# Moving the normalising step of three layernorms from VectorE to GpSimd, behind GpSimd's own reciprocal root

## The chip, the cores and the metric

One Trainium2 chip (trn2), eight cores, one program on all of them with no traffic between them. The time is device microseconds of the slowest core. Engines are named PE (TensorE), DVE (VectorE), ACT (ScalarE), POOL (GpSimd) and SP (SyncE, which issues the DMAs).

## What is computed

A macaron block: a mixture-of-experts layer, causal attention, and the same mixture-of-experts layer again, each behind a layernorm and with a residual. Only what matters here is shown.

```python
def _layernorm(x, axis=-1, eps=1e-05):
    m = jnp.mean(x, axis=axis, keepdims=True)
    v = jnp.var(x, axis=axis, keepdims=True)
    return (x - m) / jnp.sqrt(v + eps)
...
    # attention: q, k, v from x; causal softmax; then a layernorm of out + v, gamma, beta, Wfc, bfc
    out = _layer_norm(out + v, gamma, beta)
...
    # experts: 8, top 2 of a softmax gate; every expert is computed and weighed
    for e in range(E):
        h = jnp.einsum('btd,hd->bth', x, W1[e]) + b1[e]
        a, b = jnp.split(h, 2, axis=-1)
        g = a * jax.nn.sigmoid(b)
        eo = jnp.einsum('bth,dh->btd', g, Wo) + bo
        out = out + eo * comb[..., e:e + 1]
...
x = x + 0.5 * ffn(_layernorm(x))
x = x + attn(_layernorm(x))
x = x + 0.5 * ffn(_layernorm(x))        # x: 4 x 1024 x 128, float32
```

## The kernel before

Two cores share one of the four batches. A core holds all 8 tiles (128 rows each) of its batch for the keys and values, and owns 4 of them for the output. The first expert layer runs over 8 tiles (rows 0 to 7 of the program), the second over the 4 own tiles (rows 8 to 11); so there are 12 rows times 8 experts, 96 **beats**. A beat is one row and one expert: PE makes `h` (128x512) with three matmuls, high and low parts of the float32 operands (L778 to L780); ACT takes the sigmoid of one half into `gate` (L752); DVE multiplies the other half by `gate`, with or without the row's weight of that expert, into `gated` (L1115, L1121). The four banks of `h` form a ring: beat b waits for the `gated` of beat b - 4. POOL adds up the `gated` of a row's experts (`sums`, L603, `tile_sums`, L615, both with two inputs in SBUF), and what is summed goes through a transpose (`gT`) and the down product (`dn`).

The order on every engine is written out by hand. `BEATS` lists the beats (the first: experts 0 to 2 of rows 0 and 1, then each further expert of rows 0 and 1 with a beat of row 2). Tables `PE_STAGES`, `ACT_STAGES`, `DVE_STAGES` and `POOL_STAGES` say, for each beat, which other steps an engine takes behind it; -1 is the time ahead of beat 0. An engine takes its steps strictly in this order, and semaphores make it wait for the others.

Layernorms come in three families: `f` (ahead of both expert layers, 12 tiles in the 7 groups of `NORM_GROUPS`, the first three of 2, 2 and 4 tiles, the rest of one tile), `a` (ahead of attention, 8 tiles in the 5 groups of `KEY_GROUPS`) and `y` (behind attention, 4 tiles, one at a time). Each group goes through five steps: `*_stat` and `*_mean` on DVE (bn_stats, bn_aggr: L988, L993); `*_rs` on POOL (variance plus epsilon, L564, then the power -1/2, L566); `*_norm` on DVE (L997, one tensor_scalar for each tile, which subtracts the mean and multiplies by the root, both as one number for each partition); and a transpose on PE (`xT` L788, `aT` L836, `yT` L895). The normalised rows are `xn`, `xa` and `yn`; the last two lie in the memory of `w1_raw` and show as `w_raw` in the trace. `x` shows as `ident_x`, the prepared high and low parts of the expert weights as `w_h` (ACT, L667) and `w_l` (DVE, L953, for experts 0 to 4, POOL, L590, for 5 to 7), and the `sub` that comes ahead of them on POOL (experts 1 to 7) as L584 and on DVE (expert 0) as L978.

Of the kernel before, what the change touches and what calls it, by code (L numbers as in the profile page):

```python
# [1282 lines left out]
```

## Time and profile before

| | |
|---|---|
| time, median of 3 runs | 148.66 us (148.21 to 149.15) |
| the profiled execution: span of its slowest core | 146.4 us |
| spans of the eight cores | 143.5 to 146.4 us |
| busy: PE, DVE, ACT, POOL | 118.6, 108.4, 86.4, 76.4 us |
| share of the chain that ended last: PE, issue, DVE, ACT | 40%, 21%, 17%, 12% |

The profile is of one execution, and its own time is known only by this span. The median of the runs is 2.3 us above it, which is what lies ahead of the first and behind the last instruction. The profile's busy time is a sum over engines that overlap; the chain says which of them the end waited for.

### The profile page before, as it was taken

Reading aid. Unit: us, or ns where it says so; the run is one execution under the profiler, and the core shown is the slowest. Engines: PE = TensorE matmul, PEld = TensorE weight load, DVE = VectorE, ACT = ScalarE, POOL = GpSimd, SP = SyncE. Lnnn points to the kernel's source line nnn. Section 1 sums busy time; section 2 is a strip of 40 time slices with the busy share of each in tenths; the row PEclk is TensorE's granted clock in tenths of the full one; section 3 lists DMA queues with packets and bytes.
Section 4 is the critical chain, followed back from the end, with each engine's and each line's share of the span. In section 5 each row is a group of like instructions: output and inputs, shape, how many; then the busy total and the mean of one; then the engine's idle time right before and its main releaser. Section 6 shows DMA issues by size and latency. Waiting matters only on the chain.

```text
span 146.4 us, 2901 instructions; the slowest of 8 cores (143.5 to 146.4 us)
## 1 busy us (share of the span) xinstructions
PE 118.6 (81%) x542; PEld 88.7 (61%) x542; DVE 108.4 (74%) x373; ACT 86.4 (59%) x225; POOL 76.4 (52%) x101
## 2 busy tenths in 40 slices
PE   5759839999696879998959598965996798979744
PEld 2258627886484448876728474843764686568443
DVE  0268997699799989978574696953895299998941
ACT  4033544787776444424959635399568987678420
POOL 3236872464189991579354446650222167867900
PEclk9999985799999999999999999999999999999968
DMA  4999970000000000000000000000000000000011
GB/s 84 197 302 323 318 265 1 2 4 0 0 4 0 0 0 0 7 2 0 0 0 0 4 0 0 0 2 0 4 2 0 2 0 2 0 4 4 0 36 36
DMA packets 2321, 5.89 MB, mean 40 GB/s; under 512 B 256, under 2 KB 1024, under 8 KB 2304
## 3 DMA queue, kind: packets, MB, share of 16 engines
q1 hardware_dynamic: 2304, 5.71, 13.5%
q8 instruction: 5, 0.08, 0.2%
q14 instruction: 12, 0.10, 0.2%
HBM read 5.45 MB, written 0.26 MB: 39 GB/s over the span
## 4 chain that ended last, share of the span: by engine, by line
PE 40%; issue 21%; DVE 17%; ACT 12%; DMA 5%; POOL 2%; DVEq 1%; SPq 1%; ACTq 0%; POOLq 0%
PE h L778 10%; PE h L779 8%; PE h L780 8%; DMA w_raw<-w 5%; ACT gate L752 5%; DVE gated L1121 3%; DVE w_l L953 2%; ACT L752 2%; PE bank_S L888 2%; PE bank_S L818 1%; DVE gated L1115 1%; ACT L745 1%; ACT w_raw L745 1%; DVE g_sum L1151 1%; DVE chosen L1058 1%
## 5 line engine op out<-in xcount | busy, mean ns | idle before, releaser
L778 PE MATMUL h<-w_h,xT_h 128*128 128x512 f32 x96 | 43.3, 451 | 6.4 <-DVE gated L1121 2.9
L752 ACT ACTIVATE gate<-h 128x256 f32<-128x256 f32 x96 | 35.4, 382 | 17.6 <-PE h L780 17.0
L615 POOL TENSOR_TENSOR gated<-gated 128x512 f32<-128x512 f32 x27 | 34.6, 1284 | 12.8 <-ACT gated L724 6.1
L779 PE MATMUL h<-w_l,xT_h 128*128 128x512 f32 x96 | 39.1, 407 | 0.0
L780 PE MATMUL h<-w_h,xT_l 128*128 128x512 f32 x96 | 38.9, 405 | 0.0
L1121 DVE SCALAR_TENSOR_TENSOR gated<-h,comb,gate 128x256 f32<-128x256 f32 x56 | 25.4, 471 | 6.2 <-ACT gate L752 5.9
L778 PEld LDWEIGHTS h<-w_h,xT_h 128*128 128x128 f32 x96 | 19.0, 198 | 12.5 <-issue 9.8
L780 PEld LDWEIGHTS h<-w_h,xT_l 128*128 128x128 f32 x96 | 18.8, 196 | 4.6
L779 PEld LDWEIGHTS h<-w_l,xT_h 128*128 128x128 f32 x96 | 18.9, 197 | 2.2
L1115 DVE TENSOR_TENSOR gated<-h,gate 128x256 f32<-128x256 f32 x40 | 16.1, 415 | 4.6 <-ACT gate L752 4.6
L724 ACT ACTIVATE gated<-gated,comb 128x256 f32<-128x256 f32 x34 | 16.5, 504 | 3.8 <-DVE comb_sum L1105 3.6
L584 POOL TENSOR_TENSOR w_raw<-w_raw 128x512 f32<-128x512 f32 x7 | 8.8, 1277 | 4.5 <-DMA w_raw<-w 4.5
L603 POOL TENSOR_TENSOR gated<-gated 128x1024 f32<-128x1024 f32 x3 | 7.3, 2426 | 6.1 <-ACT gated L724 5.9
L564 POOL TENSOR_TENSOR f_var_eps<-f_mean_var,ln_eps 128x1 f32<-128x1 f32 (+2 forms) x7 | 1.6, 234 | 13.1 <-DVE f_mean_var L993 13.1
L667 ACT ACTIVATE w_h<-w_raw 128x512 fp32r<-128x512 f32 x8 | 5.0, 626 | 5.4 <-DVE w_raw L978 3.4
L564 POOL TENSOR_TENSOR a_var_eps<-a_mean_var,ln_eps 128x2 f32<-128x2 f32 (+1 forms) x5 | 1.1, 223 | 13.0 <-DVE a_mean_var L993 13.0
L745 ACT ACT_TABLE_LOAD x5 | 6.4, 1283 | 1.3 <-DVE neg_max L1201 1.3
L988 DVE BATCH_NORM_STATS2 f_stats<-ident_x 128x6 f32<-128x128 f32 x12 | 3.0, 282 | 4.0 <-DMA ident_x<-x 3.9
L997 DVE TENSOR_SCALAR w_raw<-ident_x,a_mean_var,a_rstd 128x128 f32<-128x128 f32 x8 | 5.1, 672 | 1.0 <-POOL a_rstd L566 0.9
L953 DVE TENSOR_TENSOR w_l<-w_raw,w_h 128x512 fp32r<-128x512 f32 x5 | 4.9, 985 | 1.3 <-ACT w_h L667 1.3
L997 DVE TENSOR_SCALAR xn<-ident_x,f_mean_var,f_rstd 128x127 f32<-128x127 f32 x12 | 5.6, 499 | 0.3 <-POOL f_rstd L566 0.2
L590 POOL TENSOR_TENSOR w_l<-w_raw,w_h 128x512 fp32r<-128x512 f32 x3 | 3.9, 1289 | 3.5 <-ACT w_h L667 3.5
(200 smaller groups left out, 221.0 us busy)
## 6 DMA issues: line engine op xcount, KB each, us to landing
w_raw<-w SPq DMA_DIRECT2D x8, 512.0 KB, 10.2
params_rows<-params SPq DMA_DIRECT2D x1, 641.0 KB, 15.2
ident_x<-x SPq DMA_DIRECT2D x1, 256.0 KB, 13.6
out<-ident_x SPq DMA_DIRECT2D x4, 64.0 KB, 1.6
...
```

Source lines behind the costliest of these rows:

```text
L584: pool.tensor_tensor(w1_raw[:, e, 0, :], w1_raw[:, e, 0, :], w1_raw[:, e, 1, :], ALU.subtract)\
L615: ins = pool.tensor_tensor(g[:, 0:2, :], g[:, 0:2, :], g[:, e:e + 2, :], ALU.add)
L724: act.activation(gated[:, r % G_RING, e, :], gated[:, r % G_RING, e, :], ACT.Copy, scale=comb[:, r, e:e + 1])\
L745: act.activation(probs[:, j, 4 * c * P:4 * c * P + w], bank[BANK["sc", j, c]][:, 0:w], ACT.Exp, bias=neg_max[:, j:j + 1], accum_out=row_su ...
L752: act.activation(gate[:, b % RING, :], h_bank[b % RING][:, H:2 * H], ACT.Sigmoid).then_inc(gate_done, 1)
L778: pe.matmul(dst, a_h, b_h, start=True, stop=False)
L779: pe.matmul(dst, a_h, b_l, start=False, stop=False)
L780: return pe.matmul(dst, a_l, b_h, start=False, stop=True)
L953: dve.tensor_tensor(w1_l[:, e, :], w1_raw[:, e, 0, :], w1_h[:, e, :].bitcast(F32), ALU.subtract)\
L997: return dve.tensor_scalar(dst, src, mv[:, t, 0:1], rstd[:, t:t + 1], ALU.subtract, ALU.mult)
L1115: dve.tensor_tensor(gated[:, r % G_RING, e, :], h_bank[b % RING][:, 0:H], gate[:, b % RING, :], ALU.mult)\
L1121: dve.scalar_tensor_tensor(out=gated[:, r % G_RING, e, :], in0=h_bank[b % RING][:, 0:H], scalar=comb[:, r, e:e + 1], in1=gate[:, b % RING, :],
```

## The change

POOL takes the normalising step as well. The three steps `f_rs`, `a_rs` and `y_rs` become `f_norm`, `a_norm` and `y_norm` at the same places of `POOL_STAGES`; behind the power, POOL waits for its own result and runs the tensor_scalars of the group. From `DVE_STAGES` the 16 `*_norm` entries are gone, 24 instructions in all. The semaphores `f_rs`, `a_rs` and `y_rs` are gone, and `f_xn`, `a_xn`, `y_xn` are raised by POOL. No other step changes its place.

```diff
 DVE_STAGES = {
-    -1: "f_stat 0, wg_sub, f_mean 0, sub 0, wgl, f_norm 0, wl 0, xT 0, ...",
+    -1: "f_stat 0, wg_sub, f_mean 0, sub 0, wgl, wl 0, xT 0, ...",
-    1: "f_norm 1, choose 0, w0 0",
+    1: "choose 0, w0 0",
 POOL_STAGES = {
-    -1: "f_rs 0, sub 1, sub 2, sub 3, f_rs 1, sub 4, sub 5, sub 6, sub 7, wl 5, wl 6, f_rs 2, wl 7",
+    -1: "f_norm 0, sub 1, sub 2, sub 3, f_norm 1, sub 4, sub 5, sub 6, sub 7, wl 5, wl 6, f_norm 2, wl 7",
...
-            def rstd(mv, var, result, lo, hi, done):
+            def rstd(mv, var, result, lo, hi, *name):
                 chain.step(pool.tensor_tensor(var[:, lo:hi], mv[:, lo:hi, 1], ln_eps[:, 0:hi - lo], ALU.add), "var")
                 chain.after("var")
-                pool.tensor_tensor(result[:, lo:hi], var[:, lo:hi], minus_half[:, 0:hi - lo], ALU.pow).then_inc(done, 1)
+                chain.step(pool.tensor_tensor(result[:, lo:hi], var[:, lo:hi], minus_half[:, 0:hi - lo], ALU.pow), *name)
+                chain.after(*name)
+
+            def normalise(dst, src, mv, rstd, t):
+                return pool.tensor_scalar(dst, src, mv[:, t, 0:1], rstd[:, t:t + 1], ALU.subtract, ALU.mult)
...
+            def f_normalise(g):
+                lo, hi = NORM_GROUPS[g]
                 pool.wait_ge(f_stat, g + 1)
+                rstd(f_mv, f_var, f_rstd, lo, hi, "f_rstd", g)
+                for r in range(lo, hi):
+                    last = normalise(xn[:, r, 0:D - 1], x[:, tile_of(r), 0:D - 1], f_mv, f_rstd, r)
+                last.then_inc(f_xn, 1)
...
-            def f_normalise(g):
-                lo, hi = NORM_GROUPS[g]
-                dve.wait_ge(f_rs, g + 1)
-                if g == 0:
-                    dve.wait_ge(ones_done, 1 + E)
-                for r in range(lo, hi):
-                    last = normalise(xn[:, r, 0:D - 1], x[:, tile_of(r), 0:D - 1], f_mv, f_rstd, r)
-                last.then_inc(f_xn, 1)
```

`a_normalise` and `y_normalise` move in the same way.

The order on DVE from the `gated` of beat 0 to that of beat 3, before:

```order
L1115 TENSOR_TENSOR gated<-h,gate 128x256
L1051 TENSOR_TENSOR is_first<-expert_no,top_at 128x16
L1051 TENSOR_TENSOR is_second<-expert_no,top_at 128x16
L1115 TENSOR_TENSOR gated<-h,gate 128x256
L997 TENSOR_SCALAR xn<-ident_x,f_mean_var,f_rstd 128x127 x2
L1058 TENSOR_TENSOR chosen<-is_first,is_second 128x16
L1065 RECIPROCAL neg_inv<-sig_neg 128x16
L1115 TENSOR_TENSOR gated<-h,gate 128x256
L953 TENSOR_TENSOR w_l<-w_raw,w_h 128x512
L1115 TENSOR_TENSOR gated<-h,gate 128x256
```

and now:

```order
L1100 TENSOR_TENSOR gated<-h,gate 128x256
L1036 TENSOR_TENSOR is_first<-expert_no,top_at 128x16
L1036 TENSOR_TENSOR is_second<-expert_no,top_at 128x16
L1100 TENSOR_TENSOR gated<-h,gate 128x256
L1043 TENSOR_TENSOR chosen<-is_first,is_second 128x16
L1050 RECIPROCAL neg_inv<-sig_neg 128x16
L1100 TENSOR_TENSOR gated<-h,gate 128x256
L951 TENSOR_TENSOR w_l<-w_raw,w_h 128x512
L1100 TENSOR_TENSOR gated<-h,gate 128x256
```

`w_l` here is that of expert 3, for which beat 6 waits; the two tensor_scalars of group f 1 no longer stand ahead of it.

The order on POOL ahead of beat 0, from the `sub` of experts 1 to 3 (`w_raw<-w_raw`) to the last `w_l`, before:

```order
L584 TENSOR_TENSOR w_raw<-w_raw 128x512 x3
L564 TENSOR_TENSOR f_var_eps<-f_mean_var,ln_eps 128x2
L566 TENSOR_TENSOR f_rstd<-f_var_eps,minus_half 128x2
L584 TENSOR_TENSOR w_raw<-w_raw 128x512 x4
L590 TENSOR_TENSOR w_l<-w_raw,w_h 128x512 x2
L564 TENSOR_TENSOR f_var_eps<-f_mean_var,ln_eps 128x4
L566 TENSOR_TENSOR f_rstd<-f_var_eps,minus_half 128x4
L590 TENSOR_TENSOR w_l<-w_raw,w_h 128x512
```

and now:

```order
L582 TENSOR_TENSOR w_raw<-w_raw 128x512 x3
L550 TENSOR_TENSOR f_var_eps<-f_mean_var,ln_eps 128x2
L552 TENSOR_TENSOR f_rstd<-f_var_eps,minus_half 128x2
L556 TENSOR_SCALAR xn<-ident_x,f_mean_var,f_rstd 128x127 x2
L582 TENSOR_TENSOR w_raw<-w_raw 128x512 x4
L588 TENSOR_TENSOR w_l<-w_raw,w_h 128x512 x2
L550 TENSOR_TENSOR f_var_eps<-f_mean_var,ln_eps 128x4
L552 TENSOR_TENSOR f_rstd<-f_var_eps,minus_half 128x4
L556 TENSOR_SCALAR xn<-ident_x,f_mean_var,f_rstd 128x127 x4
L588 TENSOR_TENSOR w_l<-w_raw,w_h 128x512
```

The four `sub` of experts 4 to 7 and everything behind them stand two normalising instructions later, the last `w_l` (expert 7) six.

POOL at the first `y` group (`w_raw<-ident_x,params_rows` is `add_bfc`), before:

```order
L643 TENSOR_TENSOR w_raw<-ident_x,params_rows 128x128
L564 TENSOR_TENSOR y_var_eps<-y_mean_var,ln_eps 128x1
L566 TENSOR_TENSOR y_rstd<-y_var_eps,minus_half 128x1
L643 TENSOR_TENSOR w_raw<-ident_x,params_rows 128x128
L615 TENSOR_TENSOR gated<-gated 128x512
```

and now:

```order
L641 TENSOR_TENSOR w_raw<-ident_x,params_rows 128x128
L550 TENSOR_TENSOR y_var_eps<-y_mean_var,ln_eps 128x1
L552 TENSOR_TENSOR y_rstd<-y_var_eps,minus_half 128x1
L556 TENSOR_SCALAR w_raw<-w_raw,y_mean_var,y_rstd 128x128
L641 TENSOR_TENSOR w_raw<-ident_x,params_rows 128x128
L613 TENSOR_TENSOR gated<-gated 128x512
```

The step that stood on DVE behind the `gated` of beat 54 and `fin 5` now stands right behind the root.

## Rows read from the trace of the kernel before

**Rows 1.** Spans of the cores and their granted TensorE clock: the slowest and the fastest.
```profile
core 4: 146.4 us, clock 0.965
...
core 6: 143.5 us, clock 1.000
```
**Rows 2.** Two stages of core 4: length, PE, PEld, DVE, ACT, POOL busy, then granted clock.
```profile
22.00:37.00 15.00, 14.57 (x55) 11.35 (x55) 12.71 (x55) 10.04 (x27) 7.18 (x6) 0.81 0.01 2
37.00:60.00 23.00, 19.31 (x91) 14.64 (x92) 20.91 (x66) 13.33 (x41) 14.10 (x11) 1.00 0.00 1
```
**Rows 3.** The normalising line on core 4: durations, shortest, median, longest.
```profile
L997 DVE TENSOR_SCALAR xn<-ident_x,f_mean_var,f_rstd x12: 335/341/1298, 8.1 to 125.6; 128x127 f32<-128x127 f32 x12
L997 DVE TENSOR_SCALAR w_raw<-ident_x,a_mean_var,a_rstd x8: 333/342/1236, 61.3 to 105.1; 128x128 f32<-128x128 f32 x8
```
**Rows 4.** Core 4, DVE in order of time: start, duration, what.
```profile
16.36 2.45 DVE L997 TENSOR_SCALAR xn<-ident_x,f_mean_var,f_rstd 128x127 f32<-128x127 f32 x2 [0.17 <-POOL f_rstd L566]
18.74 1.27 DVE L1058 TENSOR_TENSOR chosen<-is_first,is_second 128x16 f32<-128x16 f32 x1
...
20.37 1.38 DVE L953 TENSOR_TENSOR w_l<-w_raw,w_h 128x512 fp32r<-128x512 f32 x1
...
32.40 1.10 DVE L997 TENSOR_SCALAR xn<-ident_x,f_mean_var,f_rstd 128x127 f32<-128x127 f32 x4
```
**Rows 5.** The same stretch on POOL.
```profile
15.56 0.70 POOL L566 TENSOR_TENSOR f_rstd<-f_var_eps,minus_half 128x2 f32<-128x2 f32 x1
16.23 4.97 POOL L584 TENSOR_TENSOR w_raw<-w_raw 128x512 f32<-128x512 f32 x4
...
31.14 1.29 POOL L590 TENSOR_TENSOR w_l<-w_raw,w_h 128x512 fp32r<-128x512 f32 x1
```
**Rows 6.** The same stretch on PE; the bracket is idle time and its releaser.
```profile
19.07 0.41 PE L788 MATMUL bank_T<-ident_x,xn 128*128 128x128 f32 x2 [1.24 <-DVE xn L997]
...
21.90 0.77 PE L778 MATMUL h<-w_h,xT_h 128*128 128x512 f32 x1 [1.71 <-DVE w_l L953]
...
37.82 0.47 PE L778 MATMUL h<-w_h,xT_h 128*128 128x512 f32 x1 [1.24 <-DVE gated L1115]
```
**Rows 7.** One stage, columns as in rows 2: core 4, then core 6.
```profile
22.00:28.00 6.00, 6.00 (x17) 4.89 (x18) 4.42 (x23) 3.11 (x7) 2.56 (x2) 0.53 0.00 1
...
22.00:28.00 6.00, 5.93 (x28) 4.88 (x29) 6.00 (x34) 4.79 (x15) 2.57 (x2) 1.00 0.01 1
```
**Rows 8.** Core 6, PE: the beat that answers to 37.82 on core 4.
```profile
35.32 0.47 PE L778 MATMUL h<-w_h,xT_h 128*128 128x512 f32 x1 [1.27 <-DVE gated L1121]
```
**Rows 9.** POOL by line and shape, core 4: busy us, mean ns.
```profile
L628 POOL TENSOR_TENSOR g_sum<-gated 128x256 f32<-128x256 f32 x5 | 3.7, 734 | 0.8 <-POOL gated L615 0.6
...
L643 POOL TENSOR_TENSOR w_raw<-ident_x,params_rows 128x128 f32<-128x128 f32 x4 | 2.0, 504 | 0.0
...
L648 POOL MEMSET xn<- 128x12 f32 x1 | 0.1, 118 | 0.0
```
**Rows 10.** Core 4, the first y group: POOL, DVE, PE.
```profile
79.19 0.56 POOL L566 TENSOR_TENSOR y_rstd<-y_var_eps,minus_half 128x1 f32<-128x1 f32 x1
...
81.42 0.48 DVE L1121 SCALAR_TENSOR_TENSOR gated<-h,comb,gate 128x256 f32<-128x256 f32 x1 [2.41 <-ACT gate L752]
...
82.60 0.30 PE L895 MATMUL bank_T<-ident_x,w_raw 128*128 128x128 f32 x1 [1.52 <-DVE w_raw L997]
...
83.22 0.48 PE L778 MATMUL h<-w_h,xT_h 128*128 128x512 f32 x1
```
**Rows 11.** Core 4, the third a group (DVE) and second y group (POOL, PE).
```profile
84.39 1.49 DVE L997 TENSOR_SCALAR w_raw<-ident_x,a_mean_var,a_rstd 128x128 f32<-128x128 f32 x2 [0.53 <-POOL a_rstd L566]
...
89.46 0.56 POOL L566 TENSOR_TENSOR y_rstd<-y_var_eps,minus_half 128x1 f32<-128x1 f32 x1
...
91.59 0.30 PE L895 MATMUL bank_G<-ident_x,w_raw 128*128 128x128 f32 x1 [0.77 <-DVE w_raw L997]
```
**Rows 12.** Core 4, the last y group: DVE.
```profile
120.08 1.24 DVE L997 TENSOR_SCALAR w_raw<-w_raw,y_mean_var,y_rstd 128x128 f32<-128x128 f32 x1 [0.21 <-POOL y_rstd L566]
```

More of the change, by code:

```diff
@@ L249 @@
 DVE_STAGES = {
-    -1: "f_stat 0, wg_sub, f_mean 0, sub 0, wgl, f_norm 0, wl 0, xT 0, wl 1, lg 0, top 0, f_stat 1, below 0, f_mean 1, wl 2",
+    -1: "f_stat 0, wg_sub, f_mean 0, sub 0, wgl, wl 0, xT 0, wl 1, lg 0, top 0, f_stat 1, below 0, f_mean 1, wl 2",
     0: "places 0",
-    1: "f_norm 1, choose 0, w0 0",
+    1: "choose 0, w0 0",
     2: "wl 3",
@@ L332 @@
     29: "tile_sums 3 4",
-    31: "tile_sums 3 6, a_rs 0",
+    31: "tile_sums 3 6, a_norm 0",
     35: "tile_sums 4 2",
     37: "tile_sums 4 4",
-    39: "tile_sums 4 6, a_rs 1",
+    39: "tile_sums 4 6, a_norm 1",
     43: "tile_sums 5 2",
@@ L339 @@
     47: "tile_sums 5 6",
-    51: "tile_sums 6 2, add_bfc 0, y_rs 0, add_bfc 1",
-    53: "tile_sums 6 4, a_rs 2",
-    55: "tile_sums 6 6, f_rs 3, y_rs 1",
+    51: "tile_sums 6 2, add_bfc 0, y_norm 0, add_bfc 1",
+    53: "tile_sums 6 4, a_norm 2",
+    55: "tile_sums 6 6, f_norm 3, y_norm 1",
     59: "tile_sums 7 2",
     61: "tile_sums 7 4",
-    63: "tile_sums 7 6, a_rs 3, f_rs 4, add_bfc 2, a_rs 4, y_rs 2, f_rs 5",
-    67: "tile_sums 8 2, y_rs 3",
+    63: "tile_sums 7 6, a_norm 3, f_norm 4, add_bfc 2, a_norm 4, y_norm 2, f_norm 5",
+    67: "tile_sums 8 2, y_norm 3",
     69: "tile_sums 8 4, add_bfc 3",
-    71: "tile_sums 8 6, g_total 8, f_rs 6, resid 8",
+    71: "tile_sums 8 6, g_total 8, f_norm 6, resid 8",
     75: "tile_sums 9 2",
@@ L651, in _ @@
             pool.wait_ge(setup_pool, 3)
-            stages = {"f_rs": f_rstd_of, "a_rs": a_rstd_of, "y_rs": y_rstd_of, "sub": sub, "wl": w_low, "sums": sums,
+            stages = {"f_norm": f_normalise, "a_norm": a_normalise, "y_norm": y_normalise, "sub": sub, "wl": w_low, "sums": sums,
                       "tile_sums": tile_sums, "g_total": g_total, "resid": residual, "add_bfc": add_bfc}
@@ L994, in mean_variance @@
                 last.then_inc(done, 1)
-            def normalise(dst, src, mv, rstd, t):
-                return dve.tensor_scalar(dst, src, mv[:, t, 0:1], rstd[:, t:t + 1], ALU.subtract, ALU.mult)
             def f_statistics(g):
@@ L1179, in a_mean @@
                 mean_variance(a_stats, a_mv, *KEY_GROUPS[a], a_stat, "a", a)
-            def a_normalise(a):
-                lo, hi = KEY_GROUPS[a]
-                dve.wait_ge(a_rs, a + 1)
-                for t in range(lo, hi):
-                    last = normalise(xa[:, t, :], x[:, t, :], a_mv, a_rstd, t)
-                last.then_inc(a_xn, 1)
             def maximum(j, c):
@@ L1246, in _ @@
                       "bfc": bfc, "sub": sub, "wg_sub": wg_minus, "f_stat": f_statistics,
-                      "f_mean": f_mean, "f_norm": f_normalise, "top": top_two, "below": below, "places": places,
+                      "f_mean": f_mean, "top": top_two, "below": below, "places": places,
                       "choose": choose, "w0": weigh_0, "w1": weigh_1, "w2": weigh_2, "w3": weigh_3, "w4": weigh_4,
                       "w5": weigh_5, "w6": weigh_6, "fin": finish, "a_stat": a_statistics, "a_mean": a_mean,
-                      "a_norm": a_normalise, "max": maximum, "both": both_max, "total": total, "inv": invert,
+                      "max": maximum, "both": both_max, "total": total, "inv": invert,
                       "rows": rows, "last": last_pair, "g_total": g_total, "resid": residual,
-                      "y_stat": y_statistics, "y_mean": y_mean, "y_norm": y_normalise, "x2": add_fc}
+                      "y_stat": y_statistics, "y_mean": y_mean, "x2": add_fc}
             run_stages(DVE_STAGES, -1, stages)
```

31 lines of the change are left out of this document (15 added, 16 removed), and 19 rows, old and new, of the table DVE_STAGES.

## The prediction

> **What bounds the kernel now.** I read the cores first, then the stages, then for each normalising step the idle time on PE that ends with it. Cores: the slowest spans 146.4 us and the fastest 143.5 us, and the fastest is the one whose TensorE clock never fell [rows 1]. Stages: no engine is the bound all along. From 22 to 37 us PE is busy for 14.57 of 15.00 us, but at a granted clock of 0.81; from 37 to 60 us DVE is busy for 20.91 of 23.00 us [rows 2]. Where the clock holds, DVE fills the earlier stage too: core 6 shows 6.00 of 6.00 us on DVE between 22 and 28 us, where core 4, at 0.53 of the clock, shows 4.42 [rows 7]. So for the first 60 us DVE's own work and what delays it set the pace, and what DVE doesn't have to do comes off the time.
>
> The normalising line is short when nothing is in its way (335 ns) and up to 1298 ns long otherwise [rows 3]. At 16.36 us two of them take 2.45 us, while POOL runs four instructions of 1.24 us back to back; the next two-input instruction on DVE, `chosen`, takes 1.27 us for 16 elements, and `w_l` of expert 3 takes 1.38 us [rows 4, 5]. Each ends with one of POOL's. DVE waits for POOL to leave SBUF, and only the normalising work among these can be taken off DVE.
>
> By the Trainium skill (SBUF — State Buffer, Who interferes with whom), GpSimd and a DVE instruction that uses both ports, or has two SBUF inputs, lock each other out for a whole instruction. The trace agrees, as the 1298 ns against 335 ns show.
>
> **What the change removes, adds and moves.** Removed: 24 tensor_scalars from DVE, and the hand-over from POOL to DVE. Added on POOL: 24 tensor_scalars and, behind each root, a wait for its own result. That wait I take as 0.1 us, since the hand-over it replaces costs the same: the root that starts at 15.56 us and lasts 0.70 us is followed by DVE at 16.36 us [rows 4, 5]. No DMA and no other step moves, and POOL waits for nothing that it did not wait for before. What is queued on POOL behind the new instructions is the `sub` of experts 4 to 7, `w_l` of 5 to 7, and `tile_sums`.
>
> **The price of one on POOL (c)** is not in the trace. From below: a memset of 12 elements takes 118 ns [rows 9]. From above: an instruction of two inputs and 256 elements, which is two passes over 128, takes 734 ns; a subtract and a multiply done one after the other would cost twice the 504 ns of an add of 128 elements, 1.0 us [rows 9]. I take 0.5 us, the row of the same size, and keep 0.12 to 1.0 us. It has one tensor input where that add has two, and a second operation in its place.
>
> The skill (GPSIMD Engine Reference, Engine selection) speaks against the change: elementwise work belongs on VectorE, and GpSimd is about 2x slower on two-input operations, near line rate on one-input ones. By 2x, c would be 0.7 us from the 341 ns of the median [rows 3], inside the bounds, and the forecast below would come out 1.4 us higher (7 of the 24 lie on the path in steps 1 and 4, 0.2 us each); no row of the trace shows it.
>
> **Step 1, group f 1 (tiles 2 and 3).** Before, the second tensor_scalar ends at 16.36 + 2.45 = 18.81 us and PE's transpose starts at 19.07, after 1.24 us idle [rows 4, 6]. Now POOL ends it at 16.26 + 0.1 + 2 x 0.5 = 17.4 us. PE is free at 19.07 - 1.24 = 17.83, so the idle time is gone. DVE goes straight on: `chosen` starts near 16.3 in place of 18.74, and with the same delays by POOL `w_l` of expert 3 ends 2.45 us earlier, at 19.3 in place of 21.75; beat 6, which stood idle 1.71 us until 21.90 [rows 6], starts at 19.45. Gain 2.45 us. POOL's four `sub` end 1.1 us later than now, at 22.3; `w_l` of expert 7 starts at 31.14 and is needed at beat 18, which starts at 34.24, and takes part in the same shift. It comes 2.1 us later for the four normalisings of group f 2 and their wait, earlier for all that DVE releases sooner. I cost it at nothing up to c of about 1.
>
> **Step 2, the clock.** PE stood idle for 1.24 and 1.71 us with one beat in between, and behind that core 4 runs at 0.53, the lower of the two levels (1.2 against 2.4 GHz) for nearly all of six microseconds; core 6, with the same waits, kept the clock [rows 6, 7]. The beat behind them comes at 35.32 us there and at 37.82 on core 4 [rows 6, 8]: the fall costs 2.5 us. With one gap of 0.7 us left (19.45 less the end of beat 5, near 18.7), I expect it to hold on most cores; gaps of 1.2 to 1.5 us alone later on [rows 6, 10] lower nothing. But the slowest of eight counts. I take 1.7 of the 2.5 us.
>
> **Step 3, group f 2.** Its four tensor_scalars took 1.10 us on a DVE that is full when the clock holds [rows 4, 7]. PE and DVE are then about even, so I take 0.4 us.
>
> **Step 4, attention.** *y 0:* the root is ready at 79.75 us, but DVE's in-order queue stands at the `gated` of beat 54 until 81.90 and normalises at 82.02; PE idles 1.52 us [rows 10]. Now yn is there at 80.35. PE takes the transposes at once, and beat 58, which needs that `gated`, starts at 82.1 in place of 83.22: 1.1 us. *a 2:* two in 1.49 us, held up by POOL [rows 11], against 1.1 us on POOL itself: 0.4 us. *y 1:* root at 90.02, plus 0.6 is 90.6, where PE is free at 91.59 - 0.77 = 90.82: 0.77 us. *y 3:* 1.24 us on DVE against 0.6 [rows 12]: 0.5 us. The other groups have work of PE ahead of the transpose: nothing. Sum 2.8 us. These gaps lie in a stage in which ACT switches tables for the exponentials, and which waits again soon after. I take 1.2 us.
>
> Sum: 2.45 + 1.7 + 0.4 + 1.2 = 5.75 us. The profiled span of 146.4 us becomes 140.65; with the 2.3 us around it, 143.0 us against a median of 148.66.
>
> **Rivals.**
> *More comes through.* Full clock on every core (2.5), the whole 1.1 of step 3 and the whole 2.8 of step 4 make 8.85 us: 139.8 us. Against it: two engines must speed up at once.
> *Only the start comes through.* The clock still falls on some core, which the near-chance split between core 4 and core 6 speaks for, and the gaps in attention come back as waits for ACT: 2.45 us and little else, 145.5 to 146.5 us.
> *Nothing comes through.* DVE's two-input instructions are delayed by POOL's longer queue as much as they gain: 24 x 0.5 = 12 us more on POOL, in the stretches where DVE is full. If one in five of these costs DVE an instruction of POOL's (about 1.24 us), that is 6 us, the whole gain: 148.5 us. For it: every long instruction of rows 4 is of this kind. Against: it is short work in place of the long work DVE waited for anyway.
> *POOL becomes the bound (slower).* If c is well above the 0.5 us, at two microseconds say, group f 1 is ready at 20.4 us, 1.6 later than now, and `w_l` of expert 7 comes 6 x 2 = 12 us of POOL work later, against some 6 us of slack (31.14 plus 1.29 to 34.24, and POOL's idle time before it). That is 6 us, and about 1.5 us at each of two more groups: 155 us. It decides from c = 1.3 us, where the two of a group take the 2.45 us that they take now. Nothing among POOL's rows of this size is so slow [rows 9].
> *The change doesn't do what it says:* excluded, the order of instructions shows it.
>
> **How the numbers follow.** A change of 1% is about what a measurement of this kernel can tell from none. Forecast 0.47 (141.3 to 144.8), more 0.11, only the start 0.20, nothing 0.11, slower 0.11. The likeliest gives 143.0 us. The range from 139.8 to 147.8 us holds the first three and a part of the fourth. Faster by over 1% (under 147.2): the first three and a bit, 0.79; within 1%: 0.10; slower: 0.11.
>
> **What would show it.** Step 1: `chosen` near 16.3 us on DVE, beat 6 at 19.5, the four `sub` from 17.3. Step 2: a granted clock of 1.00 between 22 and 28 us on most cores. Step 3: PE's wait that ended at 37.82 ends near 33. Step 4: `yT` straight behind its beat, idle under 0.2 us. The price: the new line on POOL at about 500 ns. The forecast is wrong if that line takes over 1 us, if DVE's two-input instructions grow longer than in rows 4, or if the clock falls elsewhere once PE has caught up with DVE and waits for it.

## The result and the profile after

The change made the kernel slower. Four runs of it gave a median of 151.15 us (150.82 to 153.6), beside 148.71 us before on the same chip: ratio 1.0148, 95% interval 1.0114 to 1.0182. The forecast was 143.0 us, with a range of 139.8 to 147.8, so the sign was wrong. In some executions the cores of one die ran at a lower granted clock: the medians here include them, the ratios leave them out and so need not be the quotient of two medians, and the profile of `f01_y013` below, which fell in one, is not read. In the profiled execution the slowest core spans 149.3 us against 146.4, and DVE is busy for 100.7 us (before 108.4), POOL for 96.3 us (before 76.4). The time of this execution is known, 150.82 us, so 1.5 us lie outside the span. It is 1.5 to 1.6 us in the other executions too, so the rest of the 2.3 us between span and median before comes from a profiled execution that was faster than the median. Spans therefore differ by 2.9 us where medians differ by 2.4.

Spans and clocks, the lines that answer to [rows 1]:

```profile
core 1: 147.0 us, clock 0.988
...
core 3: 149.1 us, clock 0.977
core 4: 149.3 us, clock 0.977
```

Three stages of core 4, and the first of them on core 6; columns as in rows 2 (length, then PE, PEld, DVE, ACT and POOL busy, then the granted clock). They answer to [rows 2, 7]:

```profile
22.00:28.00 6.00, 4.81 (x16) 3.83 (x17) 6.00 (x28) 3.73 (x9) 4.69 (x5) 0.72 0.01 1
22.00:37.00 15.00, 12.64 (x50) 9.56 (x51) 13.47 (x48) 9.87 (x27) 12.64 (x12) 0.89 0.01 2
37.00:60.00 23.00, 20.12 (x95) 15.20 (x95) 20.93 (x66) 13.50 (x41) 14.69 (x12) 1.00 0.00 1
```
```profile
22.00:28.00 6.00, 5.68 (x27) 4.43 (x26) 6.00 (x28) 5.05 (x15) 4.70 (x5) 0.98 0.03 11
```

DVE is now full between 22 and 28 us on core 4 too, and the clock is better: 0.72 in place of 0.53. On the other cores it is 0.97 to 1.00 in that window, except core 3 (0.72); before, seven of the eight cores stood between 0.53 and 0.76. From 37 to 60 us nothing changed: DVE is busy for 20.93 of 23.00 us, before for 20.91.

The normalising line on POOL, shortest, median and longest in ns, against medians of 341 and 342 on DVE [rows 3]:

```profile
L556 POOL TENSOR_SCALAR xn<-ident_x,f_mean_var,f_rstd x12: 817/830/858, 6.0 to 128.3; 128x127 f32<-128x127 f32 x12
L556 POOL TENSOR_SCALAR w_raw<-ident_x,a_mean_var,a_rstd x8: 792/798/808, 60.3 to 105.6; 128x128 f32<-128x128 f32 x8
```

The start on core 4, first POOL, then DVE, then PE; they answer to [rows 4 to 6]:

```profile
16.09 0.73 POOL L552 TENSOR_TENSOR f_rstd<-f_var_eps,minus_half 128x2 f32<-128x2 f32 x1
17.00 1.67 POOL L556 TENSOR_SCALAR xn<-ident_x,f_mean_var,f_rstd 128x127 f32<-128x127 f32 x2 [0.18 <-POOL f_rstd L552]
18.64 5.01 POOL L582 TENSOR_TENSOR w_raw<-w_raw 128x512 f32<-128x512 f32 x4
...
29.45 3.23 POOL L556 TENSOR_SCALAR xn<-ident_x,f_mean_var,f_rstd 128x127 f32<-128x127 f32 x4 [0.18 <-POOL f_rstd L552]
32.65 1.28 POOL L588 TENSOR_TENSOR w_l<-w_raw,w_h 128x512 fp32r<-128x512 f32 x1
```
```profile
16.65 0.16 DVE L1043 TENSOR_TENSOR chosen<-is_first,is_second 128x16 f32<-128x16 f32 x1
...
17.22 0.76 DVE L951 TENSOR_TENSOR w_l<-w_raw,w_h 128x512 fp32r<-128x512 f32 x1
...
22.36 1.84 DVE L951 TENSOR_TENSOR w_l<-w_raw,w_h 128x512 fp32r<-128x512 f32 x1
```
```profile
18.92 0.41 PE L786 MATMUL bank_T<-ident_x,xn 128*128 128x128 f32 x2 [1.49 <-POOL xn L556]
...
19.86 0.40 PE L776 MATMUL h<-w_h,xT_h 128*128 128x512 f32 x1
...
24.34 0.59 PE L776 MATMUL h<-w_h,xT_h 128*128 128x512 f32 x1 [1.19 <-DVE w_l L951]
...
34.07 0.47 PE L776 MATMUL h<-w_h,xT_h 128*128 128x512 f32 x1 [0.62 <-POOL w_l L588]
...
36.77 0.47 PE L776 MATMUL h<-w_h,xT_h 128*128 128x512 f32 x1 [0.37 <-DVE gated L1100]
```

Step 1 happened: `chosen` starts at 16.65 us and takes 0.16 (before 18.74 and 1.27), and beat 6 starts at 19.86 us with no wait of its own. But POOL's four `sub` begin at 18.64 in place of 16.23, and now `w_l` of expert 4 falls under them: 1.84 us, and PE waits 1.19 us for it. `w_l` of expert 7 starts at 32.65, 1.5 us later than before, and PE waits 0.62 us for that.

Core 4 is the slowest, but not like most at group f 2. On the six cores whose clock held from 22 to 28 us, PE gets there earlier and waits 1.57 to 1.60 us for the four normalisings on POOL, and then 0.60 for `w_l` of expert 7; on cores 3 and 4 the first wait is 0.17 and 0.18 us. Before, PE waited for f 2 on core 6 alone, 0.45 us. Core 6 after:

```profile
32.72 0.63 PE L786 MATMUL bank_S<-ident_x,xn 128*128 128x128 f32 x4 [1.60 <-POOL xn L556]
33.96 0.47 PE L776 MATMUL h<-w_h,xT_h 128*128 128x512 f32 x1 [0.60 <-POOL w_l L588]
```

Attention, core 4: the second `a` group (POOL, then PE), the first `y` group (POOL, PE), which answers to [rows 10], and what DVE did ahead of it:

```profile
67.20 1.57 POOL L556 TENSOR_SCALAR w_raw<-ident_x,a_mean_var,a_rstd 128x128 f32<-128x128 f32 x2 [0.18 <-POOL a_rstd L552]
...
80.19 0.80 POOL L556 TENSOR_SCALAR w_raw<-w_raw,y_mean_var,y_rstd 128x128 f32<-128x128 f32 x1 [0.18 <-POOL y_rstd L552]
```
```profile
69.02 0.41 PE L834 MATMUL bank_S<-ident_x,w_raw 128*128 128x128 f32 x2 [1.61 <-POOL w_raw L556]
...
82.50 0.30 PE L893 MATMUL bank_T<-ident_x,w_raw 128*128 128x128 f32 x1 [1.17 <-DVE ident_x L1154]
```
```profile
81.67 0.48 DVE L1106 SCALAR_TENSOR_TENSOR gated<-h,comb,gate 128x256 f32<-128x256 f32 x1 [2.42 <-ACT gate L750]
82.07 0.28 DVE L1154 TENSOR_TENSOR ident_x<-bank_T,resid 128x128 f32<-128x128 f32 x1
```

The row is normalised at 80.99 us, and the transpose comes at 82.50 all the same. Its releaser is no longer the normalising but L1154, `fin 5`, which reads bank T, the bank that the transpose writes; `fin 5` stands on DVE behind the `gated` that waits for ACT. For the `a` group the transpose waits 1.61 us, before 0.39.

The last `f` group, core 4 (POOL, PE, then DVE under POOL's `tile_sums`):

```profile
127.27 0.19 POOL L550 TENSOR_TENSOR f_var_eps<-f_mean_var,ln_eps 128x1 f32<-128x1 f32 x1
127.61 0.57 POOL L552 TENSOR_TENSOR f_rstd<-f_var_eps,minus_half 128x1 f32<-128x1 f32 x1
128.35 0.84 POOL L556 TENSOR_SCALAR xn<-ident_x,f_mean_var,f_rstd 128x127 f32<-128x127 f32 x1 [0.18 <-POOL f_rstd L552]
...
134.94 4.11 POOL L613 TENSOR_TENSOR gated<-gated 128x512 f32<-128x512 f32 x3 [0.27 <-ACT gated L722]
```
```profile
129.44 0.30 PE L786 MATMUL bank_G<-ident_x,xn 128*128 128x128 f32 x1 [1.21 <-POOL xn L556]
```
```profile
135.03 1.22 DVE L1062 TENSOR_TENSOR exp_top<-exp_all,chosen 128x8 f32<-128x8 f32 x1
...
136.62 1.02 DVE L1075 SCALAR_TENSOR_TENSOR z_den<-z_all,z_top 128x1 f32<-128x1 f32 x1
```

DVE has the statistics ready at 126.61 us, but POOL is in `g_total` until 127.3. Then the chain add, root, normalise takes 1.9 us, and PE idles 1.21 us. Behind it two-input instructions of 8 and 1 elements on DVE take 1.22 and 1.02 us, beside POOL's late `tile_sums`; before they took 0.15 and 0.16. These 1.9 us are nearly all of what beats 92 to 95 have become longer (4.38 us in place of 2.32).

### The profile page after: what moved, and what is told of

The parts are those of the page before. It is cut to its first block, busy times and chain, and to the rows that moved or that the text cites. A ratio compares the mean times of both kernels' runs of the same rounds, so it can differ in the third digit from the quotient of the medians.

```text
span 149.3 us, 2900 instructions; the slowest of 8 cores (146.9 to 149.3 us)
## 1 busy us (share of the span) xinstructions
PE 118.7 (80%) x542; PEld 86.4 (58%) x542; DVE 100.7 (67%) x349; ACT 86.5 (58%) x225; POOL 96.3 (64%) x125
## 4 chain that ended last, share of the span: by engine, by line
PE 29%; issue 24%; DVE 14%; POOL 11%; ACT 9%; DMA 7%; SPq 1%; DVEq 1%; ACTq 0%; POOLq 0%
DMA ident_x<-x 7%; PE h L776 6%; PE h L778 6%; PE h L777 6%; POOL gated L613 4%; ACT gate L750 3%; PE bank_S L886 2%; POOL w_raw L556 2%; DVE gated L1106 2%; POOL xn L556 2%; ACT L750 2%; POOL a_rstd L552 1%; DVE exp_top L1062 1%; DVE comb_sum L1090 1%; DVE w_l L951 1%
## 5 line engine op out<-in xcount | busy, mean ns | idle before, releaser
L1106 DVE SCALAR_TENSOR_TENSOR gated<-h,comb,gate 128x256 f32<-128x256 f32 x56 | 25.8, 473 | 11.7 <-ACT gate L750 11.0
L776 PEld LDWEIGHTS h<-w_h,xT_h 128*128 128x128 f32 x96 | 18.5, 193 | 14.9 <-issue 12.5
L556 POOL TENSOR_SCALAR xn<-ident_x,f_mean_var,f_rstd 128x127 f32<-128x127 f32 x12 | 9.9, 830 | 1.2 <-POOL f_rstd L552 1.1
L556 POOL TENSOR_SCALAR w_raw<-ident_x,a_mean_var,a_rstd 128x128 f32<-128x128 f32 x8 | 6.3, 799 | 0.9 <-POOL a_rstd L552 0.9
L951 DVE TENSOR_TENSOR w_l<-w_raw,w_h 128x512 fp32r<-128x512 f32 x5 | 5.6, 1112 | 0.8 <-ACT w_h L665 0.8
L552 POOL TENSOR_TENSOR f_rstd<-f_var_eps,minus_half 128x1 f32<-128x1 f32 (+2 forms) x7 | 4.7, 678 | 1.0
## 6 DMA issues: line engine op xcount, KB each, us to landing
ident_x<-x SPq DMA_DIRECT2D x1, 128.0 KB, 10.4
```

Of the source, the lines that this page charges most:

```text
L556: return pool.tensor_scalar(dst, src, mv[:, t, 0:1], rstd[:, t:t + 1], ALU.subtract, ALU.mult)
L776: pe.matmul(dst, a_h, b_h, start=True, stop=False)
L951: dve.tensor_tensor(w1_l[:, e, :], w1_raw[:, e, 0, :], w1_h[:, e, :].bitcast(F32), ALU.subtract)\
L1106: dve.scalar_tensor_tensor(out=gated[:, r % G_RING, e, :], in0=h_bank[b % RING][:, 0:H], scalar=comb[:, r, e:e + 1], in1=gate[:, b % RING, :],
```

## The experiments

A kernel that keeps some groups on DVE differs from the one before only in those table entries: `x_rs n` becomes `x_norm n` on POOL, and `x_norm n` is gone from DVE. The diffs name the groups that POOL normalises. To place a gain or a loss I use the start of a beat (its first matmul) on each core of the profiled execution: the table gives the median over the eight cores of the time from one beat to another, in us, and last the span of the slowest core.

```
              ->5    5-8  8-11 11-21 21-45 45-50 50-60 60-63 63-70 79-88 88-95 95->end  slowest
before       19.45  5.23  2.96  9.27 24.23  6.92 17.55  5.22 16.91  9.37  5.12 10.19    146.4
after        18.98  2.79  3.95 10.43 23.69  8.21 17.51  6.02 16.86  9.17  7.42  9.67    149.3
half_columns 18.65  2.78  3.95  9.98 24.21  7.33 17.17  5.54 16.63  8.70  7.43  9.64    146.1
f_only       19.09  2.88  3.52 10.42 23.69  6.94 17.56  5.53 16.48  9.13  7.43  9.64    146.8
a_only       19.79  5.35  3.43  9.27 24.22  8.19 17.57  6.06 16.49  9.72  5.12 10.83    149.4
y_only       19.87  4.77  2.76  9.28 24.22  6.92 17.51  4.88 16.87  9.55  5.12 10.77    147.1
f2_back      18.84  2.78  3.95 10.16 24.21  8.19 17.52  6.02 16.90  9.17  7.42  9.67    148.2
f6_back      18.82  2.79  3.96 10.43 23.96  8.20 17.51  6.02 17.69  9.56  5.12 11.44    149.1
a_order      19.24  5.35  3.18  9.28 24.22  7.15 17.56  6.06 16.48  9.72  5.12 11.29    148.7
a34_only     19.27  5.36  3.16  9.27 24.21  6.93 17.56  5.22 17.34  9.37  6.01 11.20    147.4
f1_only      18.82  2.79  3.54 10.16 24.21  6.93 17.56  5.22 16.49  9.38  6.01 10.07    147.0
f01_only     18.59  2.79  3.96 10.15 24.20  6.93 17.55  5.22 16.48  9.61  5.12 10.78    144.7
f01_y01      18.79  2.78  3.95 10.16 24.20  6.93 17.50  4.89 16.49  9.48  5.12 10.78    144.6
f01_y01_fin  18.56  2.79  3.94 10.17 24.21  6.93 17.11  4.89 16.49  9.50  5.12 10.76    143.9
fin_alone    19.34  5.35  3.34  9.27 24.23  6.92 17.36  5.23 16.91  9.38  5.12 10.81    147.1
```

Beats 70 to 79 take 12.4 us in every one and are left out. The first column varies with the start (0.3 us and more between the cores of one kernel, and 0.6 between kernels whose start is the same). The one behind beat 95 takes one of two values on each core, so its median shifts by chance; the last section comes back to it.

### One family at a time

```diff
-POOL_F, POOL_A, POOL_Y = [], [], []
+POOL_F, POOL_A, POOL_Y = [], [], [0, 1, 2, 3]            # y_only
+POOL_F, POOL_A, POOL_Y = [0, 1, 2, 3, 4, 5, 6], [], []   # f_only
+POOL_F, POOL_A, POOL_Y = [], [0, 1, 2, 3, 4], []         # a_only
```

> Only the four y groups (one tile each) normalise on POOL; f and a stay on DVE, with the hand-over of before. Theory (what counts is the time from the root to the transpose, group by group, against the 0.8 us that POOL takes for a tile): PE's idle time in front of the first and the last y transpose goes, 0.3 and 0.7 us as in the changed kernel's beats, so about 1 us faster than before, 147.0 to 148.2 us. Rival (GpSimd's extra work delays DVE's two-input instructions wherever it stands): 3.2 us more on POOL, no gain or a loss, 148.7 to 149.5 us.

> Only the seven f groups normalise on POOL. Theory: group f 1 gives 2.0 to 2.7 us at beats 6 to 11, group f 2 (3.2 us on POOL, with w_l of expert 7 behind it) takes it back by beat 18, and group f 6 costs 1.1 us at beat 85 and up to 2 us at beat 93: 0.5 to 2.5 us slower than before, 149.2 to 151.2 us, most of the loss of the whole change. Rival (the loss sits in attention): about 147 us, faster than before by what f 1 gives.

> Only the five a groups (three of two tiles) normalise on POOL. Theory: a two-tile group takes 1.78 us on POOL (wait and two of 0.80) against 1.49 us on DVE at its worst, and group a 1 also starts later behind tile_sums on POOL: 1.0 to 2.0 us slower than before, 149.7 to 150.7 us. Rival (DVE's freed time pays for it): 147.5 to 148.7 us.

Measured: `y_only` 148.95 us, ratio 1.0009 (0.9992 to 1.0025); `f_only` 149.87 us, 1.0038 (1.0004 to 1.0072); `a_only` 151.01 us, 1.0143 (1.0122 to 1.0164). Before was 148.82. The gain forecast for `y_only` didn't come, and `f_only`, forecast as most of the loss, is a small part of it. The `a` groups alone cost as much as the whole change: 1.27 us at beats 45 to 50, 0.84 at 60 to 63, 0.35 at 79 to 88. The `f` groups gain 2.35 us at beats 5 to 8 and 0.5 at 21 to 45, and give back 0.6 at 8 to 11, 1.2 at 11 to 21 and 2.3 at 88 to 95. The `y` groups gain 0.34 us at 60 to 63 and next to nothing at 50 to 60, where 1.1 was forecast.

### The price: half of the columns

The whole change, but POOL normalises columns 0 to 63 only and leaves the rest as they are; its output is another one. To fill the other columns of `xn`, POOL also writes ones at the start, a memset of 0.74 us.

```diff
-                    last = normalise(xa[:, t, :], x[:, t, :], a_mv, a_rstd, t)
+                    last = normalise(xa[:, t, 0:D // 2], x[:, t, 0:D // 2], a_mv, a_rstd, t)
```

> The whole change, but POOL normalises only 64 of each tile's 128 columns; the others keep what lay there (ones in xn, old weights in xa and yn), so the output differs, and no other work changes. The line should then take about 0.45 us in place of 0.8, close to the 0.5 us that the prediction used. Theory (the price of one was mis-sized and the rest of the sum stands): 143 to 145.5 us. Rival (POOL's order and its waits cost the time, whatever the price): 149 to 151 us.

Measured: 147.18 us, ratio 0.9867 (0.9842 to 0.9892), 4 us less than the change, between the forecasts of the two theories. With about 0.6 us for an instruction, near the 0.5 of the forecast, the `a` groups cost 0.4 us at beats 45 to 50 in place of 1.3, and beats 57 to 60 take 0.7 us less. So the price is worth 4 us, and about 4 us of the miss are left that the price doesn't explain.

### The price by itself

The kernel before, with twelve tensor_scalars added at the end of POOL's queue, on rows that nobody uses; five with immediates and five with the numbers read from memory, at 32 to 512 columns, and two with one operation.

```diff
+            for first, second in ((0.25, 1.5), (ln_eps[:, 0:1], minus_half[:, 0:1])):
+                for n in (32, 64, 128, 256, 512):
+                    pool.tensor_scalar(probe[:, at:at + n], warm[:, 0:n], first, second, ALU.subtract, ALU.mult)
```

> The kernel before, with twelve tensor_scalars on POOL behind all its other work: two operations with two immediates, then with two numbers for each partition, at 32, 64, 128, 256 and 512 columns, and one operation each at 128. From the two sizes so far (0.58 us at 64 columns, 0.80 at 128) a fixed 0.37 us and 1.7 ns for a column. Theory (the fixed part is the reading of the two numbers for each partition): immediates 0.2 us cheaper at every size, the same slope. Rival (it is the instruction itself): both alike. If the second operation costs a pass, one operation has a clearly smaller slope.

POOL's groups of that kernel, core 4 (last number: mean ns of one):

```profile
L692 POOL TENSOR_SCALAR probe_rows<-warm_rows,ln_eps,minus_half 128x512 f32<-128x512 f32 x1 | 2.1, 2075 | 0.0
...
L692 POOL TENSOR_SCALAR probe_rows<-warm_rows 128x128 f32<-128x128 f32 x1 | 0.8, 845 | 0.0
L692 POOL TENSOR_SCALAR probe_rows<-warm_rows,ln_eps,minus_half 128x128 f32<-128x128 f32 x1 | 0.8, 792 | 0.0
L695 POOL TENSOR_SCALAR probe_rows<-warm_rows,ln_eps 128x128 f32<-128x128 f32 x1 | 0.6, 602 | 0.0
L692 POOL TENSOR_SCALAR probe_rows<-warm_rows,ln_eps,minus_half 128x64 f32<-128x64 f32 x1 | 0.6, 580 | 0.0
```

From 64 to 512 columns that is 3.3 ns for each column, and 0.37 us are left for none. (The 1.7 ns of the expectation was a wrong quotient: 0.80 less 0.58 us over 64 columns is 3.4 ns.) The second operation costs 0.19 us at 128 columns (792 less 602). The theory that the fixed part is the reading of the two numbers is refuted: immediates don't make the instruction 0.2 us cheaper at every size. At 64, 256 and 512 columns they take 515, 1067 and 1922 ns against 580, 1222 and 2075 with the numbers from memory, so 0.07 to 0.16 us less; at 32 and 128 columns they take more (490 against 468, 845 against 792). DVE was still at work beside the first of the immediates, so the difference is open within these bounds. The 0.8 us in the kernel is the plain price: it is the same here, where nothing runs beside it.

### One group back to DVE

```diff
-POOL_F, POOL_A, POOL_Y = [0, 1, 2, 3, 4, 5, 6], [0, 1, 2, 3, 4], [0, 1, 2, 3]
+POOL_F, POOL_A, POOL_Y = [0, 1, 2, 3, 4, 5], [0, 1, 2, 3, 4], [0, 1, 2, 3]      # f6_back
+POOL_F, POOL_A, POOL_Y = [0, 1, 3, 4, 5, 6], [0, 1, 2, 3, 4], [0, 1, 2, 3]      # f2_back
```

> The whole change, but the last f group (tile of row 11) is normalised on DVE again. In every core of the changed kernel and of the run with only the f groups, beats 92 to 95 take 4.38 us against 2.32 before, and they do so too with half the columns. Theory (the last group comes late on POOL, so DVE's weighing of it falls under POOL's tile_sums and its two-input instructions wait): 92 to 95 returns to 2.3 us, about 2 us faster than the changed kernel, 148.7 to 149.7 us. Rival (it is tile_sums that the longer queue on POOL pushes late, by the groups before): 92 to 95 stays at 4.4 us, 150.5 to 151.5 us.

> The whole change, but group f 2 (four tiles) is normalised on DVE again, so w_l of expert 7 follows the root on POOL at once. Theory (four at 0.8 us ahead of that w_l ate what f 1 had given): beats 11 to 18 go from 8.25 back to about 5.8 us and, with DVE full there, 18 to 21 back from 2.2 to about 3.5: 1 to 1.3 us faster than the changed kernel, 149.7 to 150.3 us. Rival (DVE needs those 1.1 us more): no difference, 151 us.

Measured: `f6_back` 150.6 us, ratio 1.0147 (1.0103 to 1.0192), no better than the change; `f2_back` 149.88 us, 1.0108 (1.0076 to 1.0141). With f 6 back, beats 88 to 95 are down by 2.3 us to what they were (`exp_top` and `z_den` take 0.15 and 0.16 us again), but the time, forecast 148.7 to 149.7 us, didn't follow. The end behind beat 95 takes 10.2 us on three cores and 11.4 to 11.7 on five, in place of 9.6 to 9.7 on all, so 0.5 or 1.8 us of the gain is gone there. Beats 63 to 70 take 0.8 us more in the median. There PE's clock decides: the three cores of the changed kernel with a granted clock of 0.79 from 100 to 108 us took 7.5 to 8.1 us for beats 68 to 70, the other five 7.0; in `f6_back` it is five cores that took 7.5 to 8.1. What f 6 costs in the end is thus not settled; it is less than the 2.3 us.

With f 2 back, beats 11 to 21 take 0.3 us less and 21 to 45 0.5 more, so that the median core is no faster from beat 5 to 45 (41.1 us against 40.9). What `f2_back` gains is not in the median core; the two slowest of the changed kernel, 3 and 4, took 41.9 us from beat 5 to 45, the others 40.9 at most, and no core of `f2_back` more than 41.1. The intervals of the two kernels overlap, so this is likely, not settled.

### The order at the second a group

All `a` groups on POOL, and at beat 39 `a_norm 1` ahead of `tile_sums 4 6`.

```diff
-    39: "tile_sums 4 6, a_norm 1",
+    39: "a_norm 1, tile_sums 4 6",
```

> Only the a groups on POOL, as in the run before, and on POOL group a 1 stands ahead of the last tile_sums of row 4 in place of behind it. Beats 45 to 50 took 8.2 us with the a groups on POOL and 6.92 before. Theory A (half of it is POOL's queue): 45 to 50 falls to 7.2 to 7.6 us, and the kernel is 0.6 to 1.0 us faster than with the old order, 150.0 to 150.4 us. Theory B (it is the two tiles at 0.8 us): stays at 8.0 us or more, 151 us.

```diff
+POOL_F, POOL_A, POOL_Y = [], [3, 4], []      # a34_only
```

> Only the two a groups of one tile (tiles 6 and 7) on POOL. Theory (a group of two tiles costs 1.78 us on POOL and one tile under 1.0, and these two have other work of PE ahead of their transposes): stages as before, 148.5 to 149 us, no change. Rival (any tile moved off DVE costs through POOL's lock): a part of the 2.2 us of all five, 149.3 us or more.

Measured: `a_order` 150.2 us, ratio 1.0079 (1.0048 to 1.0109), against 1.0143 for `a_only`, measured at another time. Beats 45 to 50 take 7.15 us, where `a_only` took 8.19 and before 6.92. Of the 1.27 us, 1.04 were the `tile_sums` in front and 0.23 the price. `a34_only` gave 149.5 us, 1.0100 (1.0057 to 1.0143), which I had not expected. Of its loss 0.9 us lie far from its two groups, at beats 92 to 95, on all eight cores; the rest is the end, long on five cores in place of one, and beats 63 to 70 (0.4 us). One instruction of DVE shows the 0.9; first `a34_only`, then before, core 4, DVE and then POOL:

```profile
132.97 1.26 DVE L1124 SCALAR_TENSOR_TENSOR z_den<-z_all,z_top 128x1 f32<-128x1 f32 x1 [0.37 <-DVE z_top L1118]
```
```profile
132.94 4.15 POOL L647 TENSOR_TENSOR gated<-gated 128x512 f32<-128x512 f32 x3 [1.72 <-ACT gated L756]
```
```profile
132.66 0.16 DVE L1090 SCALAR_TENSOR_TENSOR z_den<-z_all,z_top 128x1 f32<-128x1 f32 x1
```
```profile
132.71 4.14 POOL L615 TENSOR_TENSOR gated<-gated 128x512 f32<-128x512 f32 x3 [1.70 <-ACT gated L724]
```

Before, `z_den` starts 0.05 us ahead of POOL's first `tile_sums`, with one element in a row, and takes 0.16 us. In `a34_only` it starts 0.03 us behind it and takes 1.26 us. A shift of 0.08 us between two queues costs 0.9 us there, whatever the edit was; `f1_only` below has the same 6.01 us at beats 88 to 95.

### Only the early groups, and the first two of y

```diff
+POOL_F, POOL_A, POOL_Y = [0, 1], [], [0, 1]       # f01_y01
+POOL_F, POOL_A, POOL_Y = [0, 1], [], []           # f01_only
+POOL_F, POOL_A, POOL_Y = [0, 1], [], [0, 1, 3]    # f01_y013
+POOL_F, POOL_A, POOL_Y = [1], [], []              # f1_only
```

> Only groups f 0, f 1, y 0 and y 1 normalise on POOL, those whose stages came out shorter in the runs so far (beats 5 to 8 by 2.4 us, 60 to 63 by 0.3). Theory (each group counts for itself): 1.5 to 3 us faster than before, 145.7 to 147.3 us. Rival (what f 1 gives is taken back in the full stretch of DVE, beats 18 to 45, whatever the others do): 148 to 149 us.

> Only groups f 0 and f 1 on POOL, without the y groups. Theory (almost all of the gain of the version that was faster comes from beats 5 to 8, and y 1 gives 0.3 us): 146.0 to 146.6 us. Rival (the y groups carry the gain): 147.5 us or more.

> f 0, f 1, y 0, y 1 and also y 3 on POOL. With y 3 beats 79 to 84 came out 0.44 us shorter, and beats 84 to 88 0.6 us longer where f stayed on DVE. Theory (one takes the other back): 145.7 to 146.2 us, no difference to the version without y 3. Rival: 145.3 us.

> Only group f 1 on POOL. If the whole early gain is the two tensor_scalars that POOL's four sub held up, beats 5 to 8 take 2.8 us as with f 0 and f 1, and the ratio is near 0.99. If f 0 had a share, through the start of beat 0 or the sub of experts 4 to 7, it is nearer to 1, and beats 8 to 11 take less than 3.95 us.

Measured: `f01_y01` 145.82 us, ratio 0.9821 (0.9786 to 0.9855); `f01_only` 146.58 us, 0.9893 (0.9862 to 0.9924); `f01_y013` 146.65 us, 0.9875 (0.9843 to 0.9906); `f1_only` 147.22 us, 0.9929 (0.9887 to 0.9971). All four beat both kernels. y 3 adds nothing that the intervals show (145.7 to 146.2 us was forecast with it), and whether y 0 and y 1 add anything is open too: 0.9821 lies below the 0.9893 of `f01_only`, but `f01_y013`, measured together with `f01_only`, gave 0.9875. f 1 alone gives the whole 2.44 us at beats 5 to 8; f 0 has a share at most elsewhere (beats 8 to 11 take 3.54 us without it on POOL, 3.96 with it), and the intervals of `f1_only` and `f01_only` overlap.

These kernels also show a wait that is in the 41 us from beat 5 to 45. Two cores of `f01_only`, DVE and then POOL; first core 1, whose clock held from 22 to 28 us (1.00), then core 0, where it fell (0.72):

```profile
32.26 2.17 DVE L1124 SCALAR_TENSOR_TENSOR z_den<-z_all,z_top 128x2 f32<-128x2 f32 x1
32.03 2.37 POOL L635 TENSOR_TENSOR gated<-gated 128x1024 f32<-128x1024 f32 x1 [1.71 <-ACT gated L756]
```
```profile
32.06 0.15 DVE L1124 SCALAR_TENSOR_TENSOR z_den<-z_all,z_top 128x2 f32<-128x2 f32 x1
33.12 2.41 POOL L635 TENSOR_TENSOR gated<-gated 128x1024 f32<-128x1024 f32 x1 [3.12 <-ACT gated L756]
```

On core 1 `z_den`, two elements wide, starts 0.23 us behind POOL's `sums` and ends with it. `exp_all` ahead of it takes 1.25 us there, beside POOL's last `w_l`, and 0.17 on core 0. Core 0 took 39.6 us from beat 5 to 45, core 1 41.1. In the five profiles with f 1 on POOL and f 2 on DVE (`f01_only`, `f01_y01`, `f01_y01_fin`, `f1_only`, `f2_back`) all eight cores with a clock of 0.72 or 0.73 in that window took 39.6 to 39.7 us, and the 32 others 40.6 to 41.1: the cores whose clock fell were the faster ones. On core 6 before, the one whose clock held, `z_den` took 2.23 us in the same way.

### The bank behind the first y group

```diff
-    53: "y_mean 0, fin 4",
-    54: "fin 5, a_stat 2, a_mean 2",
+    53: "y_mean 0, fin 4, fin 5",
+    54: "a_stat 2, a_mean 2",
```

In `f01_y01_fin` on top of `f01_y01`, in `fin_alone` on the kernel before, where `y_norm 0` stays behind the `gated` of beat 54.

> Groups f 0, f 1, y 0 and y 1 on POOL, and on DVE fin 5 ahead of the gated of beat 54 in place of behind it. If bank T was what the transpose of y 0 waited for, its idle time of 1.16 us is gone, beat 58 starts some 0.85 us earlier (the gated of beat 54 then sets it), and the ratio is about 0.976. If ACT's late gate or something behind it sets the pace in any case, beats 50 to 60 stay as they were and the ratio stays at 0.982.

> The kernel before with fin 5 ahead of the gated of beat 54, all normalising on DVE. The normalising of y 0 still stands behind that gated, so the transpose waits for it: no change, 148.2 to 149.2 us. If the early read of bank T is worth something by itself, it shows here as 0.3 us or more at beats 50 to 60.

Measured: `f01_y01_fin` 145.57 us, ratio 0.9799 (0.9742 to 0.9856); `fin_alone` 148.43 us, 0.9992 (0.9963 to 1.0021). PE and DVE of `f01_y01_fin`, core 4:

```profile
78.75 0.30 PE L929 MATMUL bank_T<-ident_x,w_raw 128*128 128x128 f32 x1
...
79.80 0.47 PE L810 MATMUL h<-w_h,xT_h 128*128 128x512 f32 x1 [0.19 <-DVE gated L1155]
```
```profile
76.91 0.29 DVE L1203 TENSOR_TENSOR ident_x<-bank_T,resid 128x128 f32<-128x128 f32 x1 [0.16 <-PE bank_T L852]
79.17 0.48 DVE L1155 SCALAR_TENSOR_TENSOR gated<-h,comb,gate 128x256 f32<-128x256 f32 x1 [1.98 <-ACT gate L784]
```

The transpose has no idle time ahead of it: bank T was the hidden second wait. Beats 50 to 60 take 17.11 us in place of 17.50. So of the 1.1 us forecast for y 0 the bank held back 0.4; the rest isn't there, since the `gated` of beat 54 still waits 1.98 us for ACT, which loads two tables in between. `fin_alone` gains 0.19 us there, which its time doesn't show. The timed difference of `f01_y01_fin` from `f01_y01` lies within their intervals, and its 0.9799 is above the forecast 0.976.

## Why the prediction was wrong, by its steps

**The price c** was mis-sized: 0.80 to 0.83 us against 0.5, inside the bounds. The wait for the own result is 0.18 us, not 0.1. For a group of one that is 0.4 us more, for one of two 0.7, for f 2 1.3. `half_columns` puts the size of this at 4 us, which is enough to turn the sign: with 0.6 us for an instruction the same order of steps is faster than before. It left 147.2 us, where 143.0 was forecast; these 4 us are left to the steps below.

**Step 1** was right in mechanism. That the median core gains 2.44 us at beats 5 to 8 against the 2.45 forecast is in part luck: on core 4 beat 6 starts 2.04 us earlier (19.86 for 21.90), and PE's transpose, forecast without a wait, still waits 1.49 us for POOL. What failed is its last sentence, "I cost it at nothing up to c of about 1": the `sub` of experts 4 to 7 moved onto `w_l` of expert 4, beats 8 to 11 take 1.0 us more on the median core and PE waits 1.19 us for it. c was 0.8, under that threshold.

**Step 2** was right in that the clock comes back: it is 0.97 to 1.00 on six cores from 22 to 28 us. What failed is its gain, in two ways. First, with step 1 it counts the same time twice. From beat 5 to 45, the whole distance from core 4 (42.8 us) to core 6 (40.9), which kept its clock, is 1.9 us, the time won at beats 5 to 8 is part of it, and the median core stood at 41.6. Second, it took a held clock for time won. `f01_only` shows cores with a fallen clock 1.5 us faster than those with a held one, where `z_den` and `exp_all` miss POOL's long instructions; core 6's 40.9 us held the same wait for POOL, and were no floor. In the changed kernel `z_den` takes 0.15 us on all cores, and PE's waits for POOL at f 2 and at `w_l` of expert 7 (1.60 and 0.60 us) stand in its place. The median of the changed kernel is 40.9 us, a gain of 0.8, for which steps 1 to 3 counted 2.45 + 1.7 + 0.4 = 4.55.

**Step 3** was wrong in sign at beats 11 to 21 (+1.2 us), and gives 0.5 back from 21 to 45. It counted what DVE saves, and left out that PE would wait for f 2's own normalising on POOL, 1.60 us on six cores. Not all of the 1.2 us is f 2's: with f 1 alone on POOL (`f1_only`) that stretch takes 0.9 us more already, with `z_den` at 2.2 us on seven of eight cores. The sentence of the first paragraph that what DVE doesn't have to do comes off the time thus failed for this stretch.

**Step 4** was the other large miss: from beat 45 to the end the median core takes 87.3 us against 84.1, where 1.2 less was forecast. Its sentence "The other groups have work of PE ahead of the transpose: nothing" failed first. a 1 had 0.39 us of idle time already and costs 1.29; 1.04 of this is that the normalising stood on DVE beside `tile_sums 4 6`, and on POOL stands behind it. a 2 was to gain 0.4: beats 60 to 63 take 0.8 us more, in `a_only` too. y 0 gains nothing, for bank T. y 1 (0.34) is there in part; y 3 gives 0.44 at beats 79 to 84 (4.25 us against 4.69), which is back by beat 95 in `y_only`. f 6, which the step passed over, costs 2.3 us ahead of beat 95, of which 0.5 to 1.8 us come back behind it.

**The rivals.** *POOL becomes the bound* is what happened, in kind: POOL's queue holds up PE's transposes at f 1, f 2, a 1 and f 6. Its point of decision was wrong, c = 1.3 us; it was worked out from group f 1 alone. For the whole kernel the sign turns between 0.6 us (`half_columns`, faster than before) and 0.8; and at f 6 the price hardly counts, since beats 88 to 95 take 7.43 us with half of the columns and 7.42 with all. There the two DVE instructions behind POOL's `tile_sums` decide, 1.23 and 1.02 us with half of the columns as well. *Nothing comes through* has the right mechanism for `w_l` of expert 4, and for `exp_top` and `z_den` at the end. The statement that speaks for it in the prediction, a longer queue of POOL over DVE's two-input instructions, doesn't hold for the new instruction itself (below).
